# Reordering weight splits and value copies around the first head of a Perceiver block

**Trace summary.** The page is one execution under the profiler, slowest core; times in us unless marked ns, Lnnn a source line. Parts: engine busy times, 40 slices in busy tenths (PEclk is TensorE's granted clock), DMA queues, the critical chain, the costliest instruction groups (busy, mean ns, idle before and its releaser), DMA issues.

```text
span 715.7 us, 12890 instructions
## 1 busy us (share of the span) xinstructions
PE 705.5 (99%) x4848; PEld 563.6 (79%) x4848; DVE 512.8 (72%) x814; ACT 372.8 (52%) x559; POOL 472.1 (66%) x360
## 2 busy tenths in 40 slices
PE   8999999899999999999999999999999999999998
PEld 6788878677778788787778778777788888887886
DVE  5665897957857857757767767758667888889735
ACT  5555665644644643743743743743336677765220
POOL 1898145777776877867867867844624889985730
PEclk9999999999999999999999999999999999999999
DMA  7554513411310310311301301300300110011003
GB/s 273 207 166 144 170 51 103 162 49 41 118 45 16 117 44 19 113 43 42 103 31 44 103 29 60 104 1 16 103 0 2 45 31 31 2 41 50 16 1 117
DMA packets 25560, 51.08 MB, mean 71 GB/s; under 512 B 2352, under 2 KB 10672, under 8 KB 25520
## 3 DMA queue, kind: packets, MB, share of 16 engines
q1 hardware_dynamic: 25520, 50.53, 21.5%
HBM read 40.04 MB, written 10.49 MB: 71 GB/s over the span
## 4 chain that ended last, share of the span: by engine, by line
PE 86%; DVE 6%; ACT 2%; DMA 2%; issue 2%; POOL 1%; SPq 0%; DVEq 0%; ACTq 0%
PE pj L1583 11%; PE sc L1674 11%; PE pj L1674 10%; PE pj L1773 9%; PE tp L1583 8%; PE pv L1661 5%; PE sc L1641 4%; PE tp L1674 4%; PE pj L1951 3%; PE pv L1569 3%; PE sc L1823 2%; PE tp L1836 2%; PE pv L1847 2%; PE tp L1557 2%; PE pj L1557 2%; PE tp L1648 2%
## 5 line engine op out<-in xcount | busy, mean ns | idle before, releaser
L494 POOL TENSOR_TENSOR sw<-sw,cst 128x512 f32<-128x512 f32 x72 | 102.4, 1422 | 39.5 <-ACT sw L671 39.4
L518 POOL TENSOR_TENSOR sm<-sm,mx 128x512 f32<-128x512 f32 x64 | 72.0, 1131 | 40.7 <-DVE mx L1209 27.3
L523 POOL TENSOR_TENSOR sm<-sm,rz 128x512 f32<-128x512 f32 x64 | 66.7, 1057 | 24.1 <-DVE rz L1224 24.1
L500 POOL TENSOR_TENSOR qr<-t,sw 128x512 f32<-128x512 f32 x54 | 73.5, 1362 | 7.7
L1583 PE MATMUL tp<-x,w 128*128 128x512 f32 x288 | 76.3, 401 | 1.2 <-ACT sw L671 0.8
L793 ACT ACTIVATE sm<-sm 128x512 f32<-128x512 f32 x64 | 40.3, 633 | 61.9 <-POOL sm L518 61.9
L512 POOL TENSOR_TENSOR w<-raw,w 128x896 fp32r<-128x896 f32 x24 | 50.4, 2120 | 33.1 <-ACT w L656 33.1
L1773 PE MATMUL pj<-xh,ws 128*128 128x512 f32 x192 | 64.6, 402 | 0.2 <-ACT kb L891 0.2
L1583 PEld LDWEIGHTS tp<-x,w 128*128 128x128 f32 x288 | 51.9, 188 | 11.8 <-ACT sw L671 1.0
L656 ACT ACTIVATE w<-raw 128x1792 fp32r<-128x1792 f32 x15 | 25.6, 1707 | 59.8 <-DVE raw L1099 59.8
L1228 DVE TENSOR_TENSOR cl<-pv,ch 128x1024 fp32r<-128x1024 f32 x32 | 39.1, 1222 | 23.2 <-ACT ch L801 23.2
(11 more groups left out here) (274 smaller groups left out, 1850.4 us busy)
## 6 DMA issues: line engine op xcount, KB each, us to landing
rawd<-in_w_d SPq DMA_DIRECT2D x16, 512.0 KB, 3.2
raw<-in_w_q SPq DMA_DIRECT2D x15, 512.0 KB, 3.3
kscr<-sm SPq DMA_DIRECT2D x16, 256.0 KB, 2.1
vscr<-sm SPq DMA_DIRECT2D x16, 256.0 KB, 2.6
kr<-kscr SPq DMA_DIRECT2D x8, 512.0 KB, 3.3
vv<-vscr SPq DMA_DIRECT2D x16, 256.0 KB, 2.6
raw<-in_w_k SPq DMA_DIRECT2D x4, 512.0 KB, 6.2
cT<-in_ctxT SPq DMA_DIRECT2D x4, 512.0 KB, 7.2
```

The lines of the kernel that those rows point to most:

```text
L494: pool.tensor_tensor(bs(sw[par][:, :]), bs(sw[par][:, :]), rep(cst[:, C_SIN:C_SIN + S], HB), ALU.mult).then_inc(sin_done, 1)
L500: pool.tensor_tensor(o, bs(t1[par][:, :]), bs(sw[par][:, :]), ALU.add).then_inc(rope, 1)
L518: pool.tensor_tensor(s3, s3, per_group(mx[:, c, :], 8), ALU.subtract).then_inc(subbed, 1)
L523: pool.tensor_tensor(s3, s3, per_group(rz[:, c, :], 8), ALU.mult).then_inc(normed, 1)
```

**Timings so far.**

- median of 3 runs: 718.04 us (717.73 to 718.04)
- profiled execution: 717.73 us, span 715.7 us
- TensorE matmul (PE): busy 705.5 us, 99%
- VectorE (DVE): busy 512.8 us, 72%
- GpSimd (POOL): busy 472.1 us, 66%
- ScalarE (ACT): busy 372.8 us, 52%
- chain that ended last: PE 86%, DVE 6%, ACT 2%, DMA 2%

**Reference program.**

```python
x = x + xattn(layernorm(x), ctx[:, :64], Wq, Wk, Wv, Wd)
x = x + attn(layernorm(x), ...)
x = x + ffn(layernorm(x), ...)

def xattn(q, kv, Wq, Wk, Wv, Wd):          # causal: query i sees keys 0..i
    queries = rope((q @ Wq.T).reshape(B, 64, 32, 128))
    keys    = rope((kv @ Wk.T).reshape(B, 64, 8, 128))
    values  = (kv @ Wv.T).reshape(B, 64, 8, 128)
    # each key/value head serves 4 query heads
    p = softmax(where(causal, queries @ keys.T / sqrt(128), min))
    return (p @ values).reshape(B, 64, 4096) @ Wd.T
```

**Modification.** All edits act between the last products of head 0's queries (about 109 us) and the middle of the first head (about 150 us). On ScalarE the copies of value tiles 12 to 15 come after `first_swap(7)`, `w7_hi(3)` moves from before the first head into it, and the first head takes the order of the other heads. On VectorE `w7_lo(2)` comes after `first_t1(7)`, `w7_sum(3)` moves into the head, `w7_lo(3)` goes to GpSimd, and the wait for all value spills (`s_vs`) comes ahead of the head. On SyncE the load of the weights of block 3 (`load_q(1, 1)`) is issued after the two `load_d`.

```diff
--- before.py
+++ after.py
@@ -416,13 +416,12 @@
                         sp.wait_ge(s_ks[i], 16 * NKT // 2)
                     sp.wait_ge(wlo, 4)
                     load_kr(0)
-                if vi == 12:
-                    sp.wait_ge(wlo, 6)
-                    load_q(1, 1)
 
             sp.wait_ge(vproj, NVT)
             for i in range(2):
                 load_d(0, i)
+            sp.wait_ge(wlo, 6)
+            load_q(1, 1)
             for i in range(2):
                 sp.wait_ge(s_vs[i], 16 * NVT // 2)
             for i in range(2):
@@ -564,6 +563,8 @@
                         rope_sin(k % 2, ri(2 * n + p, k))
                         if more or p == 0 or k < 2:
                             rope_add(k % 2, ri(2 * n + p, k), q_out(p, k))
+                        if first and p == 0 and k == 0:
+                            w7_lo(3, 1)
                     if p == 0:
                         for c in range(2, 4):
                             normalise(4 * g + c, c)
@@ -780,13 +781,10 @@
             first_swap(4, A_BANK, None, 1)
             first_swap(5, B_BANK, None, 2)
             w7_hi(2, 0, raw8, 13)
-            v_copy(12)
             first_swap(6, C_BANK, None, 3)
-            v_copy(13)
             first_swap(7, T_BANK, None, 4)
-            v_copy(14)
-            v_copy(15)
-            w7_hi(3, 1, raw8, 14)
+            for i in range(12, NVT):
+                v_copy(i)
 
             def exp(n, c, scale):
                 act.wait_ge(subbed, n + 1)
@@ -810,30 +808,20 @@
                 def turn(p, k):
                     swap_q(k % 2, ri(2 * n + p, k), k, (C_BANK, cq[p], A_BANK, C_BANK)[k], 6 * n + 3 * p + 2)
 
+                exp(q, 0, X_SCALE)
+                part_copy(pc, 14 * n + 1, A_BANK)
+                exp(q + 1, 1, X_SCALE)
+                act.wait_ge(stp, 14 * n + 2)
+                wdhi(g, 0, wdh)
+                turn(0, 0)
+                wdhi(g, 1, wdh)
+                part_copy(u2, 14 * n + 3, A_BANK)
+                exp(q + 2, 2, X_SCALE)
+                p_copy(q, 0)
+                part_copy(pc, 14 * n + 4, C_BANK)
+                exp(q + 3, 3, X_SCALE)
                 if first:
-                    part_copy(pc, 14 * n + 1, A_BANK)
-                exp(q, 0, X_SCALE)
-                if not first:
-                    part_copy(pc, 14 * n + 1, A_BANK)
-                exp(q + 1, 1, X_SCALE)
-                if first:
-                    turn(0, 0)
-                    wdhi(g, 0, wdh)
-                    part_copy(u2, 14 * n + 3, A_BANK)
-                    p_copy(q, 0)
-                    part_copy(pc, 14 * n + 4, C_BANK)
-                    exp(q + 2, 2, X_SCALE)
-                    wdhi(g, 1, wdh)
-                else:
-                    act.wait_ge(stp, 14 * n + 2)
-                    wdhi(g, 0, wdh)
-                    turn(0, 0)
-                    wdhi(g, 1, wdh)
-                    part_copy(u2, 14 * n + 3, A_BANK)
-                    exp(q + 2, 2, X_SCALE)
-                    p_copy(q, 0)
-                    part_copy(pc, 14 * n + 4, C_BANK)
-                exp(q + 3, 3, X_SCALE)
+                    w7_hi(3, 1, raw8, 14)
                 c_hi(q, 0)
                 turn(0, 1)
                 p_copy(q + 1, 1)
@@ -1188,18 +1176,19 @@
                 dve.wait_ge(stp, 11 + p)
                 first_t1(4 + p, a, 1 + p)
             c_add(13, 3, C_BANK, u2)
-            w7_lo(2, 0, 0)
             dve.wait_ge(cadd, 5)
             first_t1(6, C_BANK, 3)
-            w7_lo(2, 0, 1)
             first_add(4, 4)
             first_add(5, 5)
             c_add(14, 4, C2, u2b)
             dve.wait_ge(cadd, 6)
             first_t1(7, C2, 4)
+            w7_lo(2, 0, 0)
+            w7_lo(2, 0, 1)
             first_add(6, 6)
             first_add(7, 7)
-            w7_sum(3)
+            for i in range(2):
+                dve.wait_ge(s_vs[i], 16 * NVT // 2)
 
             def mask_max(n, c):
                 s3 = bs(sm4[c][:, :])
@@ -1264,16 +1253,10 @@
                 mask_max(q + 1, 1)
                 sum_rec(q, 0)
                 c_mix(0, 0)
+                sum_rec(q + 1, 1)
+                t1_q(0, 0)
                 if first:
-                    t1_q(0, 0)
-                    sum_rec(q + 1, 1)
-                    w7_lo(3, 1, 0)
-                    w7_lo(3, 1, 1)
-                    for i in range(2):
-                        dve.wait_ge(s_vs[i], 16 * NVT // 2)
-                else:
-                    sum_rec(q + 1, 1)
-                    t1_q(0, 0)
+                    w7_sum(3)
                 mask_max(q + 2, 2)
                 mask_max(q + 3, 3)
                 if not first:
```

**Forecast.** TensorE was taken to set the time, busy for 705.5 of 715.7 us. The sum was 718.0 + 3.9 (stall ahead of tile 14) + 0.4 (first head) = 722.3 us, range 720.6 to 723.9.

**Outcome.** New time over old: 1.0121, so slower.

The changed kernel takes 725.0 us (median of 4 runs, 724.4 to 727.7) against 717.88 us: ratio 1.0121, 95% interval 1.0104 to 1.014. By these medians it is 7.1 us slower, and outside the predicted range. The ratio says more, 8.7 us: it fits the mean of all 19 executions of the changed kernel on record, which lie between 724.4 and 728.2 us with a median of 726.8. The profiled execution took 725.23 us, its span is 723.3 us.

A forecast was written before the change was run, and what follows sets the result against it.

The forecast's parts named there:

- The stall ahead of tile 14: Value tile 14 waits for `v_copy(12)`, now behind `first_swap(7)` on ScalarE and finished about 119.3: some 3.9 us of TensorE waiting.
- What follows an idle TensorE: Matmuls behind the wait at value tile 14: no term in the sum, which priced only the 3.9 us wait.
- The first head: TensorE's waits in the first head: +0.8 us for the first swap, about 0.4 less for two others, +0.4 net.
- the swap behind another sum: First head: the swap behind the old 0.8 us wait now follows `sum_rec(q + 1)`, another 0.7 to 0.9; counted +0.8 us.
- two shorter waits: First head: TensorE's other two waits, 1.4 and 1.0 us before, get about 0.4 us less.
- the copy of `pt` behind the third exponential: First head, ScalarE: `p_copy(q, 0)` goes behind the third exponential; named without a price of its own.
- the weight split on GpSimd: First head: `w7_lo(3)` on GpSimd takes about 4 us and should end before the product that needs it.
- The wait for the spills: The first mask waits until all values are spilled; VectorE's extra slack from the stall is lost to that.
- No measurable change, the strongest counter-case: The stall lets everything else get ahead, all three first-head waits vanish: 718.7 us; chance of within 0.2% 0.06.

**Why the prediction was right in direction and wrong in size.**

The forecast was 722.3 us: 718.0, a stall of TensorE of 3.9, and 0.4 for the first head. The kernel took 725.0 us.

**The main cause** is that the copies of value tiles 12 and 13, which free the banks for tiles 14 and 15, were put behind the last swap on ScalarE. TensorE then idles 4.2 us ahead of value tile 14, and runs that tile at half its clock. With only these copies put back the time fell from 725.0 to 718.28 us (before: 717.49 us in the same comparison); with only the copies made late, the kernel before rose to 724.96 us.

**The stall ahead of tile 14: right.** The prediction followed the copy back through the swap, `first_t1`, `c_add`, two adds and GpSimd's sum, and said 3.9 us. It measured 4.2 us. That the size fits so well is partly luck. From the end of GpSimd's sum to the start of tile 14 the chain took 5.85 us where the prediction had 4.8, above all because the two adds took 2.4 us and not 1.4. On the other side the sum itself took 1.29 us instead of 1.93 and so ended earlier.

**What follows an idle TensorE: left out, and this step failed.** The sum took the stall as the whole price and put nothing for the matmuls behind it. Behind the gap the granted clock was 0.50, and the 12 matmuls of tile 14 took 5.25 us instead of 2.72: 2.5 us more. With 16 otherwise useless matmuls in the gap the clock stayed at 1.00 and the tile took 2.82 us. By itself this gave back only 0.5 us by the medians and 1.0 us by the traces, since another wait, that for the value spills, then held the first head: with that wait moved back as well the kernel took 722.53 us. So the 2.5 us are shown as TensorE's time; their share of the total is known only roughly.

**The first head: right in kind, too small in size.** The prediction said +0.4 us: +0.8 for the swap behind another sum, -0.4 for two shorter waits. The stretch from tile 15 to the end grew by 2.3 us, and by 2.1 with the copies put back. The terms that the prediction priced came out about as said. The swap cost 0.6 us. The two other waits and the copy of `pt` behind the third exponential, a move that the prediction named without a price, give 0.3 us back together: TensorE waits 1.2 us for `pt` and then 1.2 us less for `cq`.

What failed is the weight split on GpSimd, taken at about 4 us and free. Its halves took 3.1 us each, 6.2 in all. They were done in time for their own product, but they held up the rope steps behind them, and through these a swap and a copy on ScalarE and a subtraction on VectorE: the changed kernel falls 1.0 us further behind there, 0.7 us of it as a wait. Beside the split, another subtraction on VectorE took 2.00 us instead of 1.21, and TensorE falls 0.4 us behind. This is read from the traces; no run put the split alone back on VectorE. Some 0.6 us are small steps whose cause is open.

**The wait for the spills: right.** The prediction said that the slack from the stall would be lost to it. With the gap filled, TensorE's scores came 1.7 us earlier and the first mask still began at 129.46 us, as in the changed kernel (129.56); with this wait moved back the mask began at 125.44 us. With the old first head behind the same gap the kernel took 721.77 us, and its first head ran 1.6 us faster than in the kernel before; the new one took nothing from the gap (725.0 us). So the two losses add to more than the whole: 6.7 us for the copies, 3.2 us for the head, 7.1 us together (by the ratios 7.4, 3.4 and 8.7 us).

**No measurable change, the strongest counter-case: wrong.** It said that the stall lets the other engines get ahead, so that all three waits of the first head (1.4, 1.0 and 0.8 us) vanish. But the new order has waits of 1.4, 1.2, 0.7 and 0.6 us. Even with the old order behind the gap only the swap's wait vanished; those of 1.1 and 1.0 us stayed.

**Not from the change, as far as is known:** the changed kernel's profiled execution ran 1.65 us ahead, and did so already when value tile 12 began, before any edit acts. This luck hid part of the miss: the terms above were short by 2.5 us (the clock), 1.9 us (the first head) and 0.5 us (the start of tile 14), 4.9 us in all. Some 0.6 us of it were there after the first matmuls. Another 0.9 us follow a weight load. VectorE's wait for it, before and then with the first head undone, which has the same instructions up to that point:

```profile
81.08 0.43 DVE L1093 TENSOR_TENSOR raw8b<-raw8b 128x256 f32<-128x256 f32 x1 [2.08 <-DMA raw8b<-in_w_q]
```

```profile
79.79 0.43 DVE L1091 TENSOR_TENSOR raw8b<-raw8b 128x256 f32<-128x256 f32 x1 [1.01 <-DMA raw8b<-in_w_q]
```

With the late copies alone, also the same instructions up to there, the wait was 2.56 us; in the other four kernels it was 0.98 to 1.03. Why the load lands sooner in some executions is open.

**What to carry to other kernels.**

A stall of TensorE has two prices: the wait itself, and the matmuls behind it if the granted clock falls. Here the matmuls behind 4.2 us of waiting took 2.5 us more, so read the clock in the stretches after a gap. On an engine that works in order, a short operation that frees a buffer belongs ahead of one that still waits for a long chain, and work given to a half-idle engine must be priced by what it holds up behind itself, not by its own deadline. A time given back by removing one wait counts only up to the next wait: look for the one that takes over.

**What the runs showed of the hardware.**

- The same weight split of 128x896 took GpSimd 3.1 us per half in the first head of the changed kernel, while VectorE was at work on 128x1024 tensors in the same stretch; the 24 of the kernel before took 2.12 us on average. VectorE was slower there too: its two subtractions of 128x1024 took 2.32 and 2.00 us, where the median of the ten between 125 and 400 us is 1.22. That the two engines slow each other was not tried.
- After a wait of 5.8 us the clock was down to 0.51, after 4.2 us to 0.50. A wait of 2.3 us (gap filled, spill wait back) was also followed by a stretch at 0.77 on average, while the two waits of 1.4 and 1.2 us in the changed kernel's first head left it at 1.00. With 16 matmuls in the gap ahead of tile 14 it stayed at 1.00 as well.
